# A gated cross-attention block with a routed FFN: h of batches 4 to 7 turned by VectorE through DRAM, attention of the next group first on TensorE

## What was changed

In groups 2 and 3, h is no longer turned by TensorE. VectorE writes h with its columns in the order of blocks, SyncE sends it to DRAM and loads it back by blocks, VectorE turns the 32x32 blocks into `hT_whole`, and the split reads that tile from SBUF instead of PSUM. `both` is divided into `first_both` (group 0, TensorE's order unchanged) and `both` for groups 1 and 2 with a new order: on TensorE the scores of the next group stand behind the second up, the attends behind the third and the fourth, and both latents later. q of groups 2 and 3 is made earlier, in a tile of its own (`q_sent`); for group 2 ScalarE makes it from a mean that VectorE computed. The turns of q and context for the next group stand at the end of `both` on VectorE. The exponentials of groups 2 and 3 are written over the scores in `down_bank`. SyncE's list is written out in full. The three staging tiles reuse places of the weights' ring. The order in the core of the diff:

```diff
         q_blocks = raw[:, PIECES.index("fc1"), :].rearrange("p (b c w) -> p b c w", b=PAIR, c=BLOCKS)
+        h_blocks = raw[:, PIECES.index("down0") % RING, :].rearrange("p (b c w) -> p b c w", b=PAIR, c=BLOCKS)
+        hT_whole = raw[:, PIECES.index("down1") % RING, :].rearrange("p (b k t) -> p b k t", b=PAIR, k=KH)
+        q_sent = raw[:, PIECES.index("down2") % RING, :].rearrange("p (b d) -> p b d", b=PAIR)
+        h_scratch = nc.dram_tensor("h_scratch", [PAIR, P, HID], F32, kind="Internal").ap()
...
         def exp_at(n, b):
-            return down_bank[b][:, 0:TOK] if is_first(n) else tok_bank[:, b * TOK:(b + 1) * TOK]
+            return tok_bank[:, b * TOK:(b + 1) * TOK] if is_second(n) else down_bank[b][:, 0:TOK]
 
         turned_h_bank = [tok_bank, ctx_bank]
         turned_half_bank = [latT_bank, up_bank[1]]
...
                     sp.wait_ge(lo_ready["fc1"], lo_done("fc1"))
-                sp.dma_start(q_scratch[b], normed[:, b, :]).then_inc(q_written[b], 16)
+                sp.dma_start(q_scratch[b], q_sent[:, b, :]).then_inc(q_written[b], 16)
+
+            def write_h(n, b):
+                sp.wait_ge(h_ready, nth(n, b))
+                sp.dma_start(h_scratch[b], normed[:, b, :]).then_inc(h_written[b], 16)
+
+            def load_h_blocks(n, b):
+                sp.wait_ge(h_written[b], 16 * (n - 1))
+                for a in range(BLOCKS):
+                    sp.dma_start(h_blocks[quarter(a), b, :, :], blocks_of(h_scratch[b])[a]
+                                 ).then_inc(h_blocks_loaded[b], 16)
 
             def load_q_blocks(n, b):
                 sp.wait_ge(q_written[b], 16 * (n - 1))
@@ -420,20 +438,31 @@
             for b in range(PAIR):
                 load_ctx_blocks(2, b)
                 load_ctx(2, b)
-            for g in range(GROUPS - 1):
-                store(g, 0)
-                if g + 2 < GROUPS:
-                    for b in range(PAIR):
-                        write_q(g + 2, b)
-                    for b in range(PAIR):
-                        load_q_blocks(g + 2, b)
-                store(g, 1)
-                if g + 3 < GROUPS:
-                    for b in range(PAIR):
-                        load_x(g + 3, b)
-                    for b in range(PAIR):
-                        load_ctx(g + 3, b)
-                        load_ctx_blocks(g + 3, b)
+            for b in range(PAIR):
+                write_q(2, b)
+            for b in range(PAIR):
+                load_q_blocks(2, b)
+            for b in range(PAIR):
+                load_x(3, b)
+            for b in range(PAIR):
+                store(0, b)
+            for b in range(PAIR):
+                load_ctx(3, b)
+                load_ctx_blocks(3, b)
+            for b in range(PAIR):
+                write_h(2, b)
+                load_h_blocks(2, b)
+            for b in range(PAIR):
+                write_q(3, b)
+            for b in range(PAIR):
+                load_q_blocks(3, b)
+            for b in range(PAIR):
+                store(1, b)
+            for b in range(PAIR):
+                write_h(3, b)
+                load_h_blocks(3, b)
+            for b in range(PAIR):
+                store(2, b)
             store(GROUPS - 1, 0)
             for a in range(2):
                 sp.wait_ge(out_half_ready, a + 1)
...
             def down(g, b, j):
 
-                if j == 0 and not is_last(g):
+                if j == 0 and is_first(g):
                     pe.wait_ge(exp_ready, nth(g, b) + PAIR)
+                elif j == 0 and not is_last(g):
+                    pe.wait_ge(probs_lo_ready, nth_split(g, b) + PAIR)
...
-            def both(g):
+            def first_both():
+
...
+            def both(g):
+
+                n = g + 1
+                up(g, 0)
+                up(g, 1)
+                scores(n, 0)
+                scores(n, 1)
+                up(g, 2)
+                attend(n, 0)
+                up(g, 3)
+                attend(n, 1)
+                latent(g, 0)
+                down(g, 0, 0)
+                down(g, 0, 1)
+                latent(g, 1)
+                transpose_latent(g, 0)
+                down(g, 0, 2)
+                down(g, 0, 3)
+                transpose_latent(g, 1)
+                routed(g, 0)
+                for j in range(UPS):
+                    down(g, 1, j)
+                routed(g, 1)
+
...
                 act.wait_ge(rstd_ready["x"], nth(n, b))
-                if not is_first(n):
+                if is_second(n):
 
...
                        hT_hi_ready)
+
+            def shifted_q(n, b):
+
+                act.wait_ge(shift_x_ready, b + 1)
+                act.wait_ge(lo_ready["down2"], lo_done("down2"))
+                act.activation(q_sent[:, b, :], xs[:, PAIR * n + b, :], ACT.Identity, bias=shift_x[:, b:b + 1]
+                               ).then_inc(q_ready, 1)
+
+            def whole_hT_hi(n, b):
+                act.wait_ge(hT_made, nth(n, b))
+                act.wait_ge(lat_made, nth(n, b) - PAIR)
...
 
-            def both(g):
...
-                    split_hi("down3")
+                split_hi("down3")
                 scaled(g, 1)
...
-                if is_first(g):
-                    scale_affine()
+                scale_affine()
+                for b in range(PAIR):
+                    shifted_q(n + 1, b)
                 hT_hi_part(n, 0)
                 hT_hi_part(n, 1)
+
+            def both(g):
+                n = g + 1
+                relu(g, 0)
+                square(g, 0)
+                v_hi_part(n, 0)
+                relu(g, 1)
+                square(g, 1)
+                exponentials(n, 0)
+                exponentials(n, 1)
+                v_hi_part(n, 1)
+                relu(g, 2)
+                square(g, 2)
...
                 dve.tensor_copy(flat(qT, b), turned_q_bank(n, b)[:]).then_inc(qT_ready, 1)
 
-            def turn_blocks(to, blocks, loaded, n, b, ready):
+            def turn_blocks(to, blocks, loaded, n, b, ready, turned_is_free=None):
 
                 dve.wait_ge(loaded, 16 * BLOCKS * (n - 1))
-                dve.wait_ge(scores_made, nth(n, b) - PAIR)
+                if turned_is_free:
+                    turned_is_free()
+                else:
+                    dve.wait_ge(scores_made, nth(n, b) - PAIR)
...
+
+            def turn_h(n, b):
+                def turned_is_free():
+                    if n == 2:
+                        dve.wait_ge(lo_ready["down1"], lo_done("down1"))
+                    else:
+                        dve.wait_ge(hT_lo_ready, nth(n, b) - PAIR)
+                turn_blocks(hT_whole[:, b, :, :], h_blocks[:, b, :, :], h_blocks_loaded[b], n, b, hT_made, turned_is_free)
+
+            def whole_hT_lo(n, b):
+                dve.wait_ge(hT_hi_ready, nth(n, b))
+                rest(hT_lo[:, :, tokens(b)], hT_whole[:, b, :, :], hT_hi[:, :, tokens(b)], hT_lo_ready)
+
+            def shift_of_x(n, b):
+
+                wait_apart(dve, x_loaded[b], 16 * (n + 1))
+                layernorm_moments("x", xs[:, PAIR * n + b, :], n, b)
+                dve.tensor_scalar(shift_x[:, b:b + 1], moments["x"][:, b, 0:1], -1.0, None, ALU.mult
+                                  ).then_inc(shift_x_ready, 1)
+
+            def make_q_sent(n, b):
+                wait_apart(dve, x_loaded[b], 16 * (n + 1))
+                layernorm_moments("x", xs[:, PAIR * n + b, :], n, b)
+                dve.tensor_scalar(q_sent[:, b, :], xs[:, PAIR * n + b, :], moments["x"][:, b, 0:1], None, ALU.subtract
+                                  ).then_inc(q_ready, 1)
+
+            def x_var(n, b):
+                dve.wait_ge(exp_ready, nth(n, b) - PAIR)
+                dve.tensor_scalar(rstd["x"][:, b, :], moments["x"][:, b, 1:2], EPS, float(TOK), ALU.add, ALU.mult
+                                  ).then_inc(var_ready["x"], 1)
...
             def make_h(n, b):
                 dve.wait_ge(rstd_ready["x1"], nth(n, b))
+                x1, to = x1_whole(n, b), normed[:, b, :]
                 if is_first(n) or is_second(n):
                     dve.wait_ge(qT_made, nth(n, b))
                 else:
-                    dve.wait_ge(qT_ready, nth(n, b))
-                dve.tensor_scalar(normed[:, b, :], x1_whole(n, b), moments["x1"][:, b, 0:1],
-                                  rstd["x1"][:, b, :], ALU.subtract, ALU.mult).then_inc(h_ready, 1)
+
+                    if n == 2:
+                        dve.wait_ge(hT_made, nth(n, b) - PAIR)
+                    x1 = x1.rearrange("p (k a r) -> p k a r", k=KH, a=BLOCKS)
+                    to = to.rearrange("p (a k r) -> p k a r", k=KH, a=BLOCKS)
+                dve.tensor_scalar(to, x1, moments["x1"][:, b, 0:1], rstd["x1"][:, b, :], ALU.subtract, ALU.mult
+                                  ).then_inc(h_ready, 1)
...
+            def turn_next(n):
+                for b in range(PAIR):
+                    turn_ctx(n, b)
+                for b in range(PAIR):
+                    turn_q(n, b)
+
...
```

(137 more changed lines are left out.)

## The computation

```python
def xattn(key, value, query):
    sim = jnp.einsum('ncs,nds->ncd', key, query) * KC ** (-0.5)
    sim = jax.nn.softmax(sim, axis=1)
    return jnp.einsum('ncd,nds->ncs', sim, value)

def ffn(h):                                   # HID, INT, LAT, NE = 512, 1024, 256, 8
    logits = jnp.einsum('bsh,he->bse', h, gate_w)
    routing_weights, _ = jax.lax.top_k(logits, 2)
    shared_out = jnp.einsum('bsi,ih->bsh', jax.nn.relu(h @ up_w) ** 2, down_w)
    x_latent = jnp.einsum('bsh,hl->bsl', h, fc1_w)
    expert_out = jnp.einsum('bsl,lm->bsm', x_latent, expert_w)
    moe_out = expert_out * jnp.sum(routing_weights, axis=-1, keepdims=True)
    return _layernorm(shared_out + jnp.einsum('bsl,lh->bsh', moe_out, fc2_w), ln_gamma, ln_beta)

x = x + jnp.tanh(g_xattn[0]) * xattn(ctx, ctx, _layernorm(x))
x = x + jnp.tanh(g_ffn[0]) * ffn(_layernorm(x))
```

## The kernel as it stood

| what | value |
|---|---|
| time, median of three runs | 155.27 us (155.0 to 155.4) |
| profiled execution, its own time and its span | 155.22 us, span 153.4 us |
| busy in the span | TensorE 145.3 us (95%), VectorE 93.4 (61%), ScalarE 63.8 (42%), GpSimd 56.3 (37%) |
| chain that ended last | TensorE 90%, DMA 3%, VectorE 3% |
| first matmul of the first up | group 1 at 53.88 us, group 2 at 86.51, group 3 at 119.22 |
| waits of TensorE in the whole span | 3.1 us in four waits, all before 53.88 us |
| in group 2, TensorE | up 3 ends where the scores begin, 98.02; latent 0 at 98.83, scores of batch 1 at 100.37, first down at 101.18 |
| in group 2, TensorE, one up | 24 matmuls 0.12 us apart |
| in group 2, second up | its last matmul at about 92.14; relu on ScalarE from 92.46, its second square ends at 94.28 |

### Its profile

How to read it: one execution, slowest core, us unless ns; L and a number is a source line. 1 busy time by engine, 2 the same in 40 slices (tenths; PEclk the granted TensorE clock), 3 DMA queues, 4 the chain that set the end, 5 groups by cost and what they waited for, 6 DMA issues and landing times.

```text
span 153.4 us, 2772 instructions
## 1 busy us (share of the span) xinstructions
PE 145.3 (95%) x952; PEld 130.8 (85%) x952; DVE 93.4 (61%) x225; ACT 63.8 (42%) x120; POOL 56.3 (37%) x67
## 2 busy tenths in 40 slices
PE   7799899999999999999999999999999999999960
PEld 7574599999888899998888899998888999988960
DVE  1657877747587798537777897365875613141524
ACT  3368599977421118663103057462011165520000
POOL 1127899999819614400144018000163100000101
PEclk9999999999999999999999999999999999999998
DMA  4999998875100055760000344000000110000102
GB/s 143 261 352 363 339 395 268 230 134 150 46 2 0 9 208 163 262 188 1 0 2 0 120 157 136 0 0 0 0 0 0 73 68 0 0 2 4 68 0 68
DMA packets 14416, 16.16 MB, mean 105 GB/s; under 512 B 1732, under 2 KB 9412, under 8 KB 14404
## 3 DMA queue, kind: packets, MB, share of 16 engines
q1 hardware_dynamic: 13876, 15.49, 31.3%
q0 software_dynamic: 528, 0.52, 2.2%
HBM read 12.34 MB, written 3.15 MB: 101 GB/s over the span
## 4 chain that ended last, share of the span: by engine, by line
PE 90%; DMA 3%; DVE 3%; SPq 1%; issue 1%; DVEq 0%
PE down_bank L453 12%; PE down_bank L451 12%; PE down_bank L452 12%; PE up_bank L453 8%; PE up_bank L452 7%; PE up_bank L451 7%; PE down_bank L492 5%; PE lat_bank L451 4%; PE lat_bank L452 4%; PE lat_bank L453 4%; DMA ctx<-in_ctx_dram 3%; PE tok_bank L458 2%; PE ctx_bank L458 1%; PE ctx_bank L453 1%; PE ctx_bank L452 1%; PE ctx_bank L451 1%
## 5 line engine op out<-in xcount | busy, mean ns | idle before, releaser
L451 PE MATMUL down_bank<-down_hi,act_hi 128*128 128x512 f32 (+1 forms) x72 | 27.9, 388 | 0.0
L451 PE MATMUL up_bank<-hT_hi,up_hi 128*128 128x256 f32 x96 | 27.3, 284 | 0.0
L453 PE MATMUL up_bank<-hT_hi,up_lo 128*128 128x256 f32 x96 | 27.2, 283 | 0.0
L452 PE MATMUL up_bank<-hT_lo,up_hi 128*128 128x256 f32 x96 | 27.2, 283 | 0.0
L453 PE MATMUL down_bank<-down_hi,act_lo 128*128 128x512 f32 (+1 forms) x72 | 26.5, 369 | 0.0
L452 PE MATMUL down_bank<-down_lo,act_hi 128*128 128x512 f32 (+1 forms) x72 | 26.4, 367 | 0.0
L1219 POOL TENSOR_TENSOR rstd_x<-rstd_x,neg_half 128x1 f32<-128x1 f32 x16 | 9.3, 602 | 39.2 <-DVE rstd_x L937 33.2
L1219 POOL TENSOR_TENSOR rstd_y<-rstd_y,neg_half 128x1 f32<-128x1 f32 x8 | 4.4, 548 | 45.7 <-DVE rstd_y L937 39.3
L451 PEld LDWEIGHTS up_bank<-hT_hi,up_hi 128*128 128x128 f32 x96 | 18.4, 191 | 0.2
L452 PEld LDWEIGHTS up_bank<-hT_lo,up_hi 128*128 128x128 f32 x96 | 18.4, 191 | 0.1
L453 PEld LDWEIGHTS up_bank<-hT_hi,up_lo 128*128 128x128 f32 x96 | 18.4, 191 | 0.0
(11 more groups left out here) (163 smaller groups left out, 337.7 us busy)
## 6 DMA issues: line engine op xcount, KB each, us to landing
xs<-in_x_dram SPq DMA_DIRECT2D x8, 256.0 KB, 4.1
ctx<-in_ctx_dram SPq DMA_DIRECT2D x8, 256.0 KB, 3.9
raw<-in_L_ffn_up_w_dram SPq DMA_DIRECT2D x4, 512.0 KB, 8.0
raw<-in_L_ffn_down_w_dram SPq DMA_DIRECT2D x4, 512.0 KB, 5.5
out_dram<-xs SPq DMA_DIRECT2D x7, 256.0 KB, 2.1
raw<-in_L_ffn_fc_w_dram SPq DMA_DIRECT2D x2, 512.0 KB, 7.6
raw<-in_ctx_dram SPq DMA_DIRECT2D x16, 64.0 KB, 3.1
q_scratch<-normed SPq DMA_DIRECT2D x4, 256.0 KB, 2.0
```

The source lines that it names most:

```text
L451: pe.matmul(to, a_hi, b_hi, start=begins, stop=False)
L452: pe.matmul(to, a_hi, b_lo, start=False, stop=False)
L453: mm = pe.matmul(to, a_lo, b_hi, start=False, stop=ends)
```

## Expected

TensorE, busy for 95% of the span, was taken as the bound. The sum was 155.3 - 1.9 + 0.1 = 153.5 us, with a small loss at attend, 8 times in 10 between 152.8 and 155.1.

## On the chip

Run time went down by 1.0%.

The changed kernel takes 153.32 us (median of 16 runs) beside 155.15 us for the kernel before (16 runs taken with it); the ratio is 0.990, with a 95% interval of 0.988 to 0.9925. The profiled execution took 153.25 us, its span is 151.5 us, 1.9 us shorter than before.

What follows compares the result with a forecast made beforehand.

Steps and rivals of the forecast that it cites:

- TensorE bounds the kernel: Whole span: TensorE is busy for 95% of it, so time falls only by what leaves it and rises by added waits.
- The price: Turns of h on TensorE, groups 2 and 3: about 0.45 us per block of four transposes, 1.8 us for four.
- Two scores side by side: Scores on TensorE, moved by the new order: two next to each other save perhaps 0.1 us.
- The way through DRAM: Second h, ready some 18.5 us into its group: chain ends at about 28 us, next group begins at about 31.8.
- The first attend: After the second up: probabilities ready after about 4.4 us, TensorE there after about 4.6; 0 to 0.4 us a group lost.
- make_out and the turns of the next group: Late work on VectorE: ends some 4 us into the next group, ahead of its scores at 5.8 us.
- Strongest way to slower: Shared queue of the h chain: 5 us later, two group borders wait 1.5 us each, about 156.4 us; slower overall 0.11.

## Afterwards

### Why the prediction was right

The main cause is shown: the turns of h that left TensorE, four blocks of four transposes in the groups 1 and 2. With as many transposes put back on TensorE, in the changed kernel and without anything waiting for them, the time returned to that of the kernel before (155.06 us beside 154.80). With the turns simply left out of the kernel before, in its old order (its groups 2 and 3 then work on other numbers), the time fell to 152.85 us, as far as with the change (153.32); the groups 1 and 2 then took 63.44 us together, with the change 63.43.

- *TensorE bounds the kernel, so the time falls by what leaves it.* Right. In both kernels TensorE is busy for the whole of the groups 1 and 2, and its four waits lie ahead of them. VectorE got 1.7 us more work and ScalarE 1.6 us, and none of it shows.
- *The price: 0.45 us for a block, 1.8 us for four.* Right in the mechanism, a little small: put back, four blocks make the two groups 1.95 us longer, 0.49 us a block. The 0.45 us counted the block and the slower start of the matmul behind it; where the other 0.04 us lies was not resolved.
- *Two scores side by side save perhaps 0.1 us.* This step missed. With the transposes put back, the two groups in the new order take 65.38 us, in the old order 65.34: the order saves nothing on TensorE. Side by side the sixteen matmuls of two scores take 1.71 us until the next product starts, apart 0.81 us for each eight. So the one slower start that is saved behind them (0.08 to 0.09 us) is spent among them.
- *The way through DRAM ends at about 28 us of a group of 31.8.* Right. It ended 28.6 and 27.2 us after the beginning of its group, the groups took 31.75 and 31.68 us, and 3.2 and 4.5 us were left. The second h was ready at 18.3 and 19.1 us, 18.5 were forecast. The terms that the forecast named (write, issue, loads, one turn, two halves) add up to 7.8 us, and so to 26.3 us; the 1.7 us up to 28 had no term. The way took 10.3 us in group 1, with 1.4 us in the queue behind the loads of the first h, and 8.1 us in group 2.
- *The first attend is the tightest place; 0 to 0.4 us a group may be lost, 0.1 us in the sum.* The place was right, the loss did not come. In both groups the probabilities were ready 4.2 us after the second up and TensorE came there 4.7 us after it (in group 1 at 63.80 and 64.24 us): 0.4 us to spare. The same two numbers were forecast as 4.4 and 4.6; the terms of the second, two scores of 0.8 us and an up of 2.9, make 4.5.
- *make_out and the turns of the next group end some 4 us into the group, ahead of the scores.* Right: they ended 4.7 and 4.5 us into it, the scores began at 5.75.
- *Strongest way to slower: h is held in its queue; 5 us later would cost two waits of 1.5 us, 156.4 us.* It happened only in small, with the 1.4 us of group 1, and the time left over covered that. (153.5 us and two such waits make 156.5.) Such waits are what the new order keeps off: with h through DRAM and attention in its old, late place, the first up of groups 2 and 3 waited 4.4 and 3.1 us, and the time was 163.56 us. The forecast had priced such waits by their length alone; the first of the two also cost 2.1 us of clock.

The fall that was forecast is 1.8 us, and the medians fell by as much (155.15 to 153.32 us); that 153.5 us lies 0.2 us above the measured time comes mostly from the kernel before, which the forecast took at 155.3 us. The 0.1 us saved by the order and the 0.1 us lost at the attend were both not there, and it is luck that they cancel in the sum.

### What to carry to other kernels

Where TensorE is busy without a gap, as here, a transpose that it does not have to make is worth its step in the row of matmuls (0.49 us for the four 128x128 transposes of one h, in fp32), even if the other way takes a latency of 8 to 10 us, as long as that latency fits between the making of the value and its use. The rules of the Trainium skill, "VectorE: DVE Perf Modes", "Rules for kernel authors", send a 128x128 transpose to TensorE where PSUM will do as destination; here the measurement decides the other way, since TensorE was the bound and VectorE had room: 0.7 us for one h of 128x512 on VectorE, off the path. The room had to be made first, by moving the producers of h early: with the same route and attention in its old place the kernel took 8.8 us more than the kernel before.

### What the runs showed of the hardware

A wait of TensorE can cost more than its length. In the kernel with the old order and h through DRAM, TensorE had no work for 4.4 us; its granted clock fell to 0.50, the 1.2 GHz level, while it waited. When it began again at 90.47 us the clock stayed there until about 95.1 us, with the matmuls 0.21 us apart instead of 0.12, and the group took 2.1 us longer. Around the other wait in the same run, 3.1 us, the clock stayed at 1.00. The Trainium skill, "TensorE: Matmul & The Clock Gate", "HAM oscillation — how this bites in real kernels", tells of waits for data after which TensorE starts again at the low clock; the first of these two waits agrees with it, and after the second, shorter one TensorE began again at the full clock.
